# Attentions reordered at three places of a two-layer kernel, element 1's first shifted pair built in element 0's banks

## The chip, the cores and the metric

The kernel runs on the 8 cores of one Trainium2 chip. Each core computes two of the 16 batch elements and exchanges nothing with the others. The metric is the device time of the slowest core in microseconds (us). The engines of a core are named as in the profile: PE is the matrix engine TensorE, DVE is VectorE, ACT is ScalarE, POOL is GpSimd and SP is SyncE, which only issues DMAs here. Each engine runs its own program in order, and semaphores are all that ties them together.

## What is computed

For an image x of 96 channels and 16x16 pixels per element:

```python
x = x + row_lstm(x)                        # convolutional LSTM over the 16 rows, with skip weights
x = x + mix(group_norm(x))              # two 16x16 products of reflections, across and down
t = tokens(x)                              # 256 tokens of 96 channels
t = t + attention0(layer_norm(t))          # 6 heads of 16, causal softmax
t = t + experts0(layer_norm(t))            # 4 experts 96->384->96, gelu, top 2 by a softmax gate
t = t + attention1(layer_norm(t))
t = t + experts1(layer_norm(t))
return image(t)
```

Everything is in float32. Products that need it are split into a rounded high part and a low remainder, and three products of parts stand for one: high with high, low weight with high, high weight with low.

## The kernel before

A core holds both elements (element 0 and element 1) in SBUF from start to end. The first 45 us are the LSTM, the mixing and the first norm; they are not touched. After that come two layers, each with attention and experts for each of the two elements. There is no planner: the order on every engine is written out by hand, on PE from L878, on DVE from L1290, on ACT from L477. Small helper functions each issue one step and wait for the semaphores that the step needs.

PSUM has eight banks; element b owns banks 4b to 4b+3 (`own_bank`, L261). The same banks serve in turn: bank 0 of an element holds its tokens (TOK) and the gate, 2 the values V and the weighted values PV, 1 to 3 the queries and keys, 3 the transposed shift and the heads, and the six heads' scores come in three pairs in the banks (0,1), (2,3), (0,1) (`SCORES`, L265).

Attention of one element in one layer takes these steps.

- `transpose_tokens` (PE, L684) transposes the normalised tokens. ACT (`round_tokens`, L430) or DVE (`round_here`, L1176) rounds them to the high part, and DVE subtracts the remainder (`split_tokens`, L1181).
- `project_qk` (PE, L690), one for each of three pairs of heads. ACT rounds it in two instructions (`round_qk`, L435), DVE adds the low part (`split_qk`, L1186).
- `scores` (PE, L725), one for each pair. DVE takes block maxima (`reduce_scores`, L1192), and `make_shift` (L1198) lays them out. `transpose_shift` (PE, L751) turns them and ACT copies them (`copy_shift`, L451).
- `project_v` (PE, L714) and `copy_v` (ACT, L446) make the values. project_v waits for the second maximum, as its bank held scores.
- `shifted_scores` (PE, L758) computes each pair again, transposed, in eight products, and then subtracts the shift with two more. `exp` (ACT, L455), one for each head, reads the result.
- `weighted_values` (PE, L795), one for each three heads, then `copy_pv` (ACT, L460), `transpose_pv` (PE, L805), `normalise_heads` (DVE, L1206), `transpose_heads` (PE, L814), `copy_heads` (ACT, L465), `project_heads` (PE, L820) and `add_attention` (DVE, L1217).

The experts follow. `start_experts` (PE, L872) issues the first two hidden products and the gate's; `expert_hidden` and `expert_out` run over twelve chunks of 128 hidden units, with a gelu on ACT between them. `gate_steps` (L1223) are some fifteen small DVE instructions around one power on POOL (L342). `add_expert` (DVE) adds an expert's output, weighted, to the tokens. The second element's attention is finished among the first element's experts, and layer 1's first attention among layer 0's last experts.

Three more helpers matter. `keep_warm` (L541) issues products of zeros that nobody reads. `low_part` (L1024) makes the remainders of weights on DVE, ahead of their use. `round_b2` and `split_b2` (L1052, L1056) do the same for the experts' output bias of a layer. ACT loads its function table for the exponential or the gelu in `load_table` (L359).

At the three places that the diff touches the order on PE is this (0 and 1 are the elements). Layer 0: shifted pair 2 of 0, weighted values of 0 and scores of 1 in turn, transpose_pv(0), project_v(1), transpose_shift(1), transpose_heads(0), the shifted pairs of 1 with project_heads(0) after the first, weighted_values(1,0), four fillers, the tokens of 0, two fillers, the experts. Passage to layer 1: a pair of scores of 0 ahead of the output chunks 8, 9 and 10, project_v ahead of 11, then the shift, two shifted pairs, two fillers, the tokens of 1, the last shifted pair. Layer 1: the three project_qk of 1, weighted values of 0 and scores of 1 in turn, transpose_pv(0) ahead of the last scores, project_v(1), transpose_heads(0), a filler, transpose_shift(1), project_heads(0), the three shifted pairs.

Of the kernel before, what the change touches and what calls it, by code (L numbers as in the profile page):

```python
# [72 lines left out]
def build(nc, x_d, lstm_d, const_d, vecs_d, att_d, ffn_d, out_d):  # L73
    ctx = ExitStack()
    with ctx:
# [192 lines left out]
        def shifted_bank(b, j, a):  # L268
            return own_bank(0, HIDDEN[a]) if b and j == NJ - 1 else own_bank(b, SCORES[j][a])
# [88 lines left out]
        def _(act):  # L358
# [122 lines left out]
            for l in range(LAYERS):  # L481
# [18 lines left out]
                for h in range(NH):  # L500
                    exp(l, 1, h)
                load_table(2 * l + 2, ACT.Gelu)
                act.wait_ge(ffn_loaded[l], 16)
                for i in range(NI):
                    gelu(l, 0, i)
                    if i == 0:
                        copy_pv(l, 1)
# [12 lines left out]
                if l + 1 < LAYERS:  # L520
                    load_table(2 * l + 3, ACT.Exp)
                    copy_v(l + 1, 0)
                    copy_shift(l + 1, 0)
                    for h in range(NH):
                        exp(l + 1, 0, h)
                        if h == 3:
                            round_tokens(2 * l + 2, 1)
# [10 lines left out]
        def _(pe):  # L538
# [219 lines left out]
            def shifted_scores(l, b, j):  # L758

                pe.wait_ge(s_max[b], NJ * (l + 1))  # L760
# [4 lines left out]
                if j == 2 and b:  # L765
                    pe.wait_ge(exp_done[0], NH * (l + 1))
                    pe.wait_ge(pv_copied[0], l + 1)
# [12 lines left out]
                for half_block in range(2):  # L780
                    for a in range(2):
# [5 lines left out]
                           skip_group_check=True)  # L787
                if j == 0:
                    pe.wait_ge(shiftT_copied[b], l + 1)
                for a in range(2):  # L790
# [96 lines left out]
            for l in range(LAYERS):  # L887
                if l == 0:
# [10 lines left out]
                    shifted_scores(l, 0, 2)  # L899
                    weighted_values(l, 0, 0)  # L900
                    scores(l, 1, 1)
                    weighted_values(l, 0, 1)
                    scores(l, 1, 2)
                    transpose_pv(l, 0)
                    project_v(l, 1)
                    transpose_shift(l, 1)
                    transpose_heads(l, 0)
                    shifted_scores(l, 1, 0)
# [3 lines left out]
                else:  # L912
                    for j in range(NJ):
                        project_qk(l, 1, j)
                    weighted_values(l, 0, 0)
                    scores(l, 1, 0)
                    weighted_values(l, 0, 1)
                    scores(l, 1, 1)
                    transpose_pv(l, 0)
                    scores(l, 1, 2)  # L920
                    project_v(l, 1)
                    transpose_heads(l, 0)
                    keep_warm(HIDDEN[0], 1)
                    transpose_shift(l, 1)
                    project_heads(l, 0)
                    shifted_scores(l, 1, 0)
# [3 lines left out]
                keep_warm(TOK, (4, 1)[l])  # L930
# [7 lines left out]
                weighted_values(l, 1, 1)  # L938
                for i in range(NI):
                    if i == 1:  # L940
# [559 lines left out]
```

## Time and profile before

| what | us |
|---|---|
| median of 3 timed runs | 144.34 (144.22 to 144.4) |
| profiled execution | 144.98 |
| its span on the slowest core (core 7) | 143.2 |
| spans of the other cores | 141.7 to 142.4 |
| PE busy | 134.8 (94%) |
| DVE busy | 92.4 (65%) |
| ACT busy | 80.1 (56%) |
| POOL busy | 19.9 (14%) |

The span runs from the first to the last instruction of a core; what lies around it is in the execution's time as well. PE is counted as busy while a product of any kind runs, the fillers included, and the ends of its products are modelled, so its share says little on what it waits for. For that the timeline's brackets are of use: the number in a bracket is the idle time of the engine just before the row, and behind the arrow stands what ended it. The granted clock of PE was 1.000 on every core over the whole span.

### The profile page before, as it was taken

To read this page: it belongs to the slowest core of one execution; us is meant where nothing else is said; L and a number is where in the kernel's file an instruction comes from. 1 tells how busy PE (TensorE), PEld (TensorE's weight loads), DVE (VectorE), ACT (ScalarE), POOL (GpSimd) and SP (SyncE) were. 2 spreads that over 40 slices of the span, in tenths; PEclk is the share of its full clock that TensorE was granted. 3 is DMA by queue.
4 is the path that set the end of the run, shared out by engine and by line. 5 is a ranking of instruction groups with operands and counts; after the bars stand their busy time and mean duration, and the time that the engine had idled before them with its cause. 6 is when DMAs were issued, how large, how long until landed. Compare 5 with 4: busy or idle time off the path is not lost.

```text
span 143.2 us, 3641 instructions; the slowest of 8 cores (141.7 to 143.2 us)
## 1 busy us (share of the span) xinstructions
PE 134.8 (94%) x1417; PEld 111.5 (78%) x1417; DVE 92.4 (65%) x364; ACT 80.1 (56%) x224; POOL 19.9 (14%) x40
## 2 busy tenths in 40 slices
PE   6899999999898999999989999999999998999992
PEld 5577767776565888677789899989677768999991
DVE  3157767758798697594368967798277444843811
ACT  4034647777692748458454455783762765455442
POOL 7812000000013000001311050000100113014000
PEclk9999999999999999999999999999999999999999
DMA  3999991000000000000000000000000000000001
GB/s 82 182 293 310 305 368 52 7 0 5 0 0 0 2 5 0 0 5 0 0 0 5 0 0 2 5 0 2 0 5 0 0 5 0 0 0 5 0 0 55
DMA packets 1632, 6.08 MB, mean 42 GB/s; under 512 B 224, under 2 KB 656, under 8 KB 1360
## 3 DMA queue, kind: packets, MB, share of 16 engines
q1 hardware_dynamic: 1344, 5.58, 12.7%
q10 hardware_dynamic: 272, 0.28, 0.7%
q8 instruction: 11, 0.18, 0.6%
q14 instruction: 5, 0.04, 0.1%
HBM read 5.66 MB, written 0.20 MB: 41 GB/s over the span
## 4 chain that ended last, share of the span: by engine, by line
PE 71%; DVE 15%; ACT 5%; DMA 4%; issue 2%; POOL 1%; DVEq 0%
PE psum L867 14%; PE psum L544 9%; PE psum L848 5%; PE psum L579 5%; PE psum L801 4%; PE psum L852 4%; PE psum L849 4%; DMA image<-in_x 4%; DVE blk_max L1196 3%; PE psum L699 2%; ACT neg_high L442 2%; PE psum L776 2%; PE psum L561 2%; PE psum L737 2%; PE psum L700 1%
## 5 line engine op out<-in xcount | busy, mean ns | idle before, releaser
L544 PE MATMUL psum<-idle 128*128 128x512 f32 (+1 forms) x91 | 29.5, 442 | 1.2 <-DVE idle L991 1.2
L474 ACT ACTIVATE act_h<-psum,ffn_w 128x256 f32<-128x256 f32 x48 | 20.9, 471 | 16.9 <-PE psum L852 16.6
L867 PE MATMUL psum<-ffn_w,act_h 128*128 128x96 f32 x192 | 26.6, 272 | 0.0
L867 PEld LDWEIGHTS psum<-ffn_w,act_h 128*128 128x128 f32 x192 | 24.3, 191 | 0.1
L544 PEld LDWEIGHTS psum<-idle 128*128 128x128 f32 x91 | 16.9, 205 | 5.8 <-issue 1.8
L848 PE MATMUL psum<-xh,w_high 128*128 128x256 f32 x48 | 15.8, 329 | 0.3
L852 PE MATMUL psum<-xl,w_high 128*128 128x256 f32 x48 | 13.8, 287 | 0.2 <-DVE xl L1184 0.2
L336 POOL TENSOR_TENSOR ln_rstd<-ln_var,half_neg 128x2 f32<-128x2 f32 x8 | 5.6, 699 | 59.5 <-DVE ln_var L1168 59.2
L849 PE MATMUL psum<-xh,w_low 128*128 128x256 f32 x48 | 13.4, 280 | 0.0
L579 PEld LDWEIGHTS psum<-hid,lstm_w 112*48 112x48 f32 x240 | 9.4, 124 | 4.8 <-DVE hid L1118 4.4
L1196 DVE TENSOR_REDUCE blk_max<-psum 128x6 f32<-128x768 f32 x12 | 11.3, 952 | 2.7 <-PE psum L746 2.7
L442 ACT ACTIVATE neg_high<-psum,const 112x256 fp32r<-112x256 f32 x24 | 9.5, 477 | 4.3 <-PE psum L703 4.2
L457 ACT ACTIVATE probs_T<-psum 128x384 f32<-128x384 f32 x24 | 9.9, 497 | 3.3 <-PE psum L792 3.3
L579 PE MATMUL psum<-hid,lstm_w 112*48 112x32 f32 x240 | 11.2, 211 | 0.7 <-issue 0.3
L1281 DVE SCALAR_TENSOR_TENSOR tok<-psum,gate,tok 128x96 f32<-128x96 f32 x28 | 7.6, 313 | 5.1 <-PE psum L867 4.7
L1189 DVE TENSOR_TENSOR qk_split<-psum,neg_high 112x512 fp32r<-112x512 f32 x12 | 8.1, 689 | 4.0 <-ACT neg_high L442 3.8
L848 PEld LDWEIGHTS psum<-xh,w_high 128*128 128x128 f32 x48 | 9.1, 190 | 1.6 <-issue 1.5
L852 PEld LDWEIGHTS psum<-xl,w_high 128*128 128x128 f32 x48 | 9.0, 188 | 0.6 <-DVE xl L1184 0.4
L849 PEld LDWEIGHTS psum<-xh,w_low 128*128 128x128 f32 x48 | 9.1, 190 | 0.0
L342 POOL TENSOR_TENSOR g_exp<-euler,g_diff 128x8 f32<-128x8 f32 x4 | 6.5, 1636 | 18.4 <-DVE g_diff L1244 18.4
L384 ACT ACTIVATE zero_gf<-psum 112x32 f32<-112x32 f32 x16 | 3.2, 200 | 9.6 <-PE psum L579 5.9
L579 PE MATMUL psum<-hid,ws_mid 112*48 112x32 f32 x120 | 7.9, 209 | 0.0
(182 smaller groups left out, 282.5 us busy)
## 6 DMA issues: line engine op xcount, KB each, us to landing
ffn_w<-in_ffn SPq DMA_DIRECT2D x2, 1544.0 KB, 16.8
att_w<-in_att SPq DMA_DIRECT2D x2, 432.0 KB, 12.3
const<-in_const SPq DMA_DIRECT2D x1, 761.5 KB, 8.1
lstm_w<-in_lstm SPq DMA_DIRECT2D x1, 252.4 KB, 6.0
lstm_w<-in_lstm SPq DMA_DIRECT2D x1, 252.0 KB, 4.4
image<-in_x ACTq DMA_DIRECT2D x1, 192.0 KB, 5.4
out<-out_sb SPq DMA_DIRECT2D x1, 96.0 KB, 1.7
ws_mid<-in_lstm SPq DMA_DIRECT2D x1, 48.0 KB, 5.8
```

Source lines behind the costliest of these rows:

```text
L442: last = nc.scalar.activation(neg_high[:, b, j, a, :], own_bank(b, QK[j])[0:GM, a * T:(a + 1) * T], ACT.Copy, scale=neg)
L457: nc.scalar.activation(probs_T[:, b, h, :], shifted_bank(b, h // 2, h % 2)[:, 0:3 * HALF], ACT.Exp, scale=QK_SCALE[l]).then_inc(exp_done[b ...
L474: nc.scalar.activation(act_h[:, b, i % 4, :], hidden_out(b, i), ACT.Gelu, bias=part(ffn_w[l], FFN_AT, "b1")[:, i:i + 1]).then_inc(gelu_don ...
L544: mm(bank[at][:, 0:n], idle[:, 0:HALF], idle[:, 0:n], start=True, stop=True)
L579: last = mm(gate_out(r, q)[:, :, 0, :], taps[tap][:, q, :], hid[:, r, :, tap:tap + W], start=False, stop=tap == 2, skip_group_check=True)
L848: mm(out, w1_high[l][:, w], xh[:, cols], start=True, stop=False)
L849: mm(out, w1_low[l][:, w], xh[:, cols], start=False, stop=False)
L852: mm(out, w1_high[l][:, w], xl[:, cols], start=False, stop=True).then_inc(h_mm[b], 1)
L867: last = mm(out[:, t, :], act_h[:, b, i % 4, t * HALF:(t + 1) * HALF], part(ffn_w[l], FFN_AT, "w2")[:, i * C:(i + 1) * C], start=False, st ...
L1189: tt(qk_split[:, b, j, :, :].rearrange("p a t -> p (a t)"), own_bank(b, QK[j])[0:GM, :], neg_high[:, b, j, :, :].rearrange("p a t -> p (a ...
L1196: nc.vector.tensor_reduce(blk_max[:, b, 2 * j:2 * j + 2, :], pair, AX.X, ALU.max).then_inc(s_max[b], 1)
L1281: last = stt((last_tok if final else tok)[:, at, :], out[:, t, :], gate_scalar[:, at, e, :], tok[:, at, :], ALU.mult, ALU.add)
```

## The change

The weights' remainders, the bias and the tokens' rounding move on DVE and ACT; on PE the three places get another order. `shifted_scores` is split in two: `shifted_products` (eight products) and `subtract_shift` (two). The first shifted pair of either element now goes into element 0's banks 0 and 1, and the third pair of element 1 into its own banks 0 and 1; before, that one used banks 1 and 2 of element 0. `round_b2(1)` and both `split_b2` are moved, and `split_b2(l)` waits for its own layer's rounding alone.

```diff
         def shifted_bank(b, j, a):
-            return own_bank(0, HIDDEN[a]) if b and j == NJ - 1 else own_bank(b, SCORES[j][a])
+            return own_bank(0 if j == 0 else b, SCORES[j][a])
...
@@ ACT
                 for h in range(NH):
                     exp(l, 1, h)
+                if l == 0:
+                    copy_pv(l, 1)
                 load_table(2 * l + 2, ACT.Gelu)
...
-                    if i == 0:
+                    if i == 0 and l:
                         copy_pv(l, 1)
...
                     load_table(2 * l + 3, ACT.Exp)
+                    copy_shift(l + 1, 0)
                     copy_v(l + 1, 0)
-                    copy_shift(l + 1, 0)
                     for h in range(NH):
                         exp(l + 1, 0, h)
-                        if h == 3:
-                            round_tokens(2 * l + 2, 1)
...
@@ PE
             def shifted_scores(l, b, j):
-
-                pe.wait_ge(s_max[b], NJ * (l + 1))
+                shifted_products(l, b, j)
+                subtract_shift(l, b, j)
+
+            def shifted_products(l, b, j):
+
+                if j == 0 and b:
+                    pe.wait_ge(exp_done[0], NH * (l + 1))
+                else:
+                    pe.wait_ge(s_max[b], NJ * (l + 1))
...
+            def subtract_shift(l, b, j):
                 if j == 0:
                     pe.wait_ge(shiftT_copied[b], l + 1)
+                out = [shifted_bank(b, j, a) for a in range(2)]
...
                     shifted_scores(l, 0, 2)
+                    scores(l, 1, 1)
                     weighted_values(l, 0, 0)
-                    scores(l, 1, 1)
+                    scores(l, 1, 2)
                     weighted_values(l, 0, 1)
-                    scores(l, 1, 2)
+                    project_v(l, 1)
                     transpose_pv(l, 0)
-                    project_v(l, 1)
                     transpose_shift(l, 1)
+                    shifted_products(l, 1, 0)
                     transpose_heads(l, 0)
-                    shifted_scores(l, 1, 0)
+                    subtract_shift(l, 1, 0)
                     project_heads(l, 0)
                     shifted_scores(l, 1, 1)
                     shifted_scores(l, 1, 2)
                 else:
                     for j in range(NJ):
                         project_qk(l, 1, j)
-                    weighted_values(l, 0, 0)
+                    weighted_values(l, 0, 1)
                     scores(l, 1, 0)
-                    weighted_values(l, 0, 1)
+                    transpose_pv(l, 0)
                     scores(l, 1, 1)
-                    transpose_pv(l, 0)
                     scores(l, 1, 2)
                     project_v(l, 1)
+                    shifted_products(l, 1, 0)
                     transpose_heads(l, 0)
-                    keep_warm(HIDDEN[0], 1)
+                    project_heads(l, 0)
                     transpose_shift(l, 1)
-                    project_heads(l, 0)
-                    shifted_scores(l, 1, 0)
+                    subtract_shift(l, 1, 0)
                     shifted_scores(l, 1, 1)
                     shifted_scores(l, 1, 2)
                 weighted_values(l, 1, 0)
-                keep_warm(TOK, (4, 1)[l])
+                if l == 0:
+                    weighted_values(l, 1, 1)
+                    transpose_pv(l, 1)
+                keep_warm(TOK, (2, 1)[l])
                 transpose_tokens(2 * l + 1, 0)
...
                 start_experts(l, 0)
-                weighted_values(l, 1, 1)
+                if l:
+                    weighted_values(l, 1, 1)
                 for i in range(NI):
-                    if i == 1:
+                    if i == 1 and l:
                         transpose_pv(l, 1)
...
-                        if i in (8, 9, 10):
-                            scores(l + 1, 0, i - 8)
-                        if i == 11:
-                            project_v(l + 1, 0)
+                        if i == 8:
+                            scores(l + 1, 0, 0)
                     if i % 2 == 0 and i + 2 < NI:
                         expert_hidden(l, 1, i + 2)
                         expert_hidden(l, 1, i + 3)
+                    if i in (8, 9) and l + 1 < LAYERS:
+                        scores(l + 1, 0, i - 7)
                     expert_out(l, 1, i)
                 if l + 1 < LAYERS:
                     transpose_shift(l + 1, 0)
+                    project_v(l + 1, 0)
                     shifted_scores(l + 1, 0, 0)
                     shifted_scores(l + 1, 0, 1)
-                    keep_warm(NBANKS + HIDDEN[1], 2)
+                    shifted_scores(l + 1, 0, 2)
                     transpose_tokens(2 * l + 2, 1)
-                    shifted_scores(l + 1, 0, 2)
+                    weighted_values(l + 1, 0, 0)
...
@@ DVE, layer 0
                     low_part(0, 1, 3)
+                    round_b2(0)
                     reduce_scores(l, 1, 0)
                     reduce_scores(l, 1, 1)
+                    low_part(0, 1, 2)
                     reduce_scores(l, 1, 2)
                     make_shift(l, 1)
                     normalise_heads(l, 0)
-                    low_part(0, 1, 2)
-                    round_b2(0)
-                    round_b2(1)
-                    split_b2(0)
                 else:
+                    round_here(first, 1)
                     split_tokens(first, 1)
+                    low_part(1, 1, 3)
...
                 norm_stats(first + 1, 0)
+                if l == 0:
+                    split_b2(0)
                 norm_apply(first + 1, 0)
...
                 if l == 0:
+                    round_b2(1)
                     split_b2(1)
                     low_part(1, 0, 0)
...
                     reduce_scores(l + 1, 0, 0)
-                add_expert(l, 1, 2)
-                if l + 1 < LAYERS:
                     reduce_scores(l + 1, 0, 1)
-                    low_part(1, 1, 3)
                     reduce_scores(l + 1, 0, 2)
                     make_shift(l + 1, 0)
+                add_expert(l, 1, 2)
                 add_expert(l, 1, 3)
```

## Rows read from the trace of the kernel before

**Rows 1.** The page's chain that ended last, shares of the span by engine.
```profile
PE 71%; DVE 15%; ACT 5%; DMA 4%; issue 2%; POOL 1%; DVEq 0%
```
**Rows 2.** Timeline, layer 0: start us, length us, engine, line, operation, count, idle before.
```profile
65.13 1.64 ACT L457 ACTIVATE probs_T<-psum 128x384 f32<-128x384 f32 x4 [0.56 <-PE psum L792]
...
66.45 1.20 PE L544 MATMUL psum<-idle 128*128 128x512 f32 x4
...
67.49 0.38 PE L687 MATMUL psum<-const,ln_x 128*96 128x128 f32 x2
```
**Rows 3.** Timeline, layer 0, element 1's second weighted values among the first experts.
```profile
69.96 0.58 PEld L801 LDWEIGHTS psum<-probs_T,vals 128*32 128x32 f32 x12
...
70.45 1.64 POOL L342 TENSOR_TENSOR g_exp<-euler,g_diff 128x8 f32<-128x8 f32 x1 [4.07 <-DVE g_diff L1244]
70.74 0.19 PEld L848 LDWEIGHTS psum<-xh,w_high 128*128 128x128 f32 x1 [0.20 <-issue]
...
70.86 0.59 ACT L462 ACTIVATE pv_sb<-psum 96x512 f32<-96x512 f32 x1 [1.06 <-PE psum L801]
...
71.97 0.42 PEld L811 LDWEIGHTS psum<-const,pv_sb 96*128 96x128 f32 x4
...
73.29 0.15 DVE L1248 TENSOR_REDUCE g_sum<-g_exp 128x2 f32<-128x8 f32 x1
73.43 0.17 PEld L817 LDWEIGHTS psum<-const,heads 128*96 128x96 f32 x2 [0.57 <-DVE heads L1213]
```
**Rows 4.** Timeline, layer 0, the bias roundings on DVE and element 1's first expert.
```profile
62.87 0.61 DVE L1054 CAST b_high<-ffn_w 2x384 fp32r<-2x384 f32 x2
...
82.16 0.19 PEld L852 LDWEIGHTS psum<-xl,w_high 128*128 128x128 f32 x1 [0.45 <-DVE xl L1184]
```
**Rows 5.** Timeline, from layer 0's last expert to layer 1's projections of element 1.
```profile
97.03 0.19 PEld L720 LDWEIGHTS psum<-qkv_high,xh 128*128 128x128 f32 x1
...
97.70 0.53 PEld L867 LDWEIGHTS psum<-ffn_w,act_h 128*128 128x128 f32 x4
...
99.88 1.64 ACT L457 ACTIVATE probs_T<-psum 128x384 f32<-128x384 f32 x4 [0.53 <-PE psum L792]
...
101.42 0.17 PEld L687 LDWEIGHTS psum<-const,ln_x 128*96 128x96 f32 x2 [0.71 <-DVE ln_x L1173]
...
102.60 0.17 PEld L699 LDWEIGHTS psum<-xh,qkv_high 128*112 128x112 f32 x1 [0.19 <-issue]
```
**Rows 6.** Timeline, layer 1, roundings and second maximum of element 1.
```profile
103.67 2.30 ACT L442 ACTIVATE neg_high<-psum,const 112x256 fp32r<-112x256 f32 x6
...
107.05 0.19 PEld L737 LDWEIGHTS psum<-qk_split 48*128 48x128 f32 x2 [0.20 <-issue]
...
107.77 0.96 DVE L1196 TENSOR_REDUCE blk_max<-psum 128x6 f32<-128x768 f32 x1 [0.21 <-PE psum L746]
```
**Rows 7.** Timeline, layer 1, heads of element 0 and shift of element 1.
```profile
109.59 0.17 PEld L817 LDWEIGHTS psum<-const,heads 128*96 128x96 f32 x2
...
110.06 0.38 ACT L467 ACTIVATE heads_T<-psum 96x256 f32<-96x256 f32 x1
...
110.51 0.31 PEld L755 LDWEIGHTS psum<-const,shift 128*128 128x128 f32 x3 [0.57 <-DVE shift L1204]
...
110.79 0.53 PEld L823 LDWEIGHTS psum<-att_w,heads_T 97*128 97x128 f32 x4
...
111.10 0.49 ACT L453 ACTIVATE shift_T<-psum 128x384 fp32r<-128x384 f32 x1 [0.66 <-PE psum L755]
111.41 0.19 PEld L776 LDWEIGHTS psum<-qk_split 48*128 48x128 f32 x2
...
111.92 0.39 PE L792 MATMUL psum<-shift_T,neg_sel 64*128 64x384 f32 x2
...
112.34 2.41 ACT L457 ACTIVATE probs_T<-psum 128x384 f32<-128x384 f32 x6 [0.75 <-PE psum L792]
```
**Rows 8.** Busy time by stretch, core 7: PE, PEld, DVE, ACT, POOL, clock, DMA share, GB/s.
```profile
138.00:143.20 5.20, 2.59 (x21) 2.05 (x19) 1.08 (x4) 1.72 (x5) 0.00 (x0) 1.00 0.13 38
```

More of the change, by code:

```diff
@@ L764, in shifted_scores @@
                     pe.wait_ge(exp_done[b], NH * l + 2)
-                if j == 2 and b:
-                    pe.wait_ge(exp_done[0], NH * (l + 1))
-                    pe.wait_ge(pv_copied[0], l + 1)
                 def half(a, c):
@@ L1056, in split_b2 @@
             def split_b2(l):
-                dve.wait_ge(b2_rounded, LAYERS)
+                dve.wait_ge(b2_rounded, l + 1)
                 stt(b2_split[0:2, l, :, :].rearrange("p e d -> p (e d)"), b2_high[:, l, :].bitcast(F32),
```

## The prediction

> **What bounds the kernel now.** I read the page's chain of waits first: 71% of the span is TensorE (PE), 15% VectorE (DVE), 5% ScalarE (ACT) [rows 1]. So a step pays only if it shortens what PE waits for or what PE has to do on that chain. Then I read the timeline in the three places that the diff touches, and looked in each for the bracket that names what released PE, DVE or ACT. Stage A is layer 0 from element 1's scores to element 1's first expert (57 to 82 us), stage B the passage from layer 0's experts to layer 1 (97 to 103 us), stage C layer 1's attention of both elements up to the exponentials of element 1 (103 to 115 us). Outside them PE runs its experts one after the other, in an order that the diff leaves alone, so a delay at the end of a stage is carried to the end of the kernel. All times below stand on the clock of the profiled execution.
>
> **Stage A, up to the exponentials.** scores(1,1) and scores(1,2) go ahead of the weighted values, project_v ahead of transpose_pv, and element 1's first shifted pair is built in banks that are free earlier. That makes the maxima, and so the shift, earlier. But the four last exponentials, 65.13 to 66.77 [rows 2], follow shifted_scores(1,1), which still stands behind project_heads(0), and that behind copy_pv, the transposes, the normalising and copy_heads of element 0. weighted_values(0,1), which starts this head path, now comes after scores(1,2), and its transposes after project_v. The path gets later on PE by what it had to spare on DVE, where it used to queue behind the third maximum. I take nothing, with 0.3 us to either side.
>
> **Stage A, from there on.** Before, the tokens of element 0 were transposed at 67.49, after four filler products, and weighted_values(1,1) and transpose_pv(1) came later, among the experts. Now both stand ahead of the tokens. weighted_values(1,1) needs the last exponential: 66.77 plus 0.10 to start. From its start to copy_pv are 0.90 (69.96 to 70.86), the copy takes 0.59, the next wait 0.05, the transposes 0.42 [rows 3]; two fillers at 0.24 follow (1.20 for four, of which the last one's tail is not waited for) [rows 2]. That sum is 66.87 + 0.90 + 0.59 + 0.05 + 0.42 + 0.48 = 69.3; the parts overlap by about 0.1, so the tokens are transposed at 69.2 instead of 67.49: 1.7 us late, and the first hidden products of the experts with them.
>
> PE gets this back: 0.78 for the weighted values (69.96 to 70.74), about 0.4 for the transposes, 0.57 that it waited at 73.43 for the heads of element 1, which are now long normalised [rows 3]. Together 1.75, so PE reaches the third pair of hidden products when it did before. The table load, which now stands behind copy_pv, ends before the first gelu's product is there.
>
> The gate does not get it back. Its powers on POOL end at 72.09 (70.45 + 1.64); DVE took them up at 73.29, since it was waiting for the heads [rows 3]. With everything 1.7 later the powers end at 73.79 and DVE goes on at 73.83: 0.54 late. From there DVE has hardly a gap until it has split element 1's tokens, for which PE waits already at 82.16 (0.45 on the weight loads) [rows 4]. In this stretch stands one more instruction, round_b2(1), at half of 0.61 for two, 0.31 [rows 4]. It was hidden before under DVE's wait for the projection. 0.54 + 0.31 less about 0.1 of small gaps: I take **0.75 us**. The bounds: 0.2, if the shares of the gate lose nothing and round_b2 alone is paid; 1.1, if PE falls behind too by the 0.3 of the part above. split_b2(0), moved between the statistics and their use, lies under POOL's power; without this cover it would cost as much as the rounding.
>
> **Stage B.** project_v leaves its place before expert_out 11, so the last expert output ends 0.67 earlier (97.03 to 97.70), and the tokens of element 1 are normalised 0.67 earlier, at about 100.75 instead of 101.42 [rows 5]. But the same 0.67 stand now between transpose_shift and shifted_scores(0,0), whose products therefore start as before; only its subtraction no longer waits for the copy of the shift, which brings the exponentials from 99.88 to some 99.73. shifted_scores(0,2) has moved ahead of the tokens' transposes and needs two exponentials: 99.73 + 2 x 0.41 (1.64 for four), plus 0.10, is 100.65. The transposes and shifted_scores(0,2) together took 1.18 (101.42 to 102.60) and do so in the other order: 101.83. Then weighted_values(0,0), 0.78, which now fills the time in which DVE rounds and splits the tokens: 102.61, and one more wait of about 0.1 between groups: project_qk(1,0) starts at 102.7, not 102.60. The 0.67 are lost in front of the pair. I take **+0.1 us**; bounds -0.3 (the pair does not wait for the exponentials) and +0.3 (the rounding on DVE, which ACT did before, is late). low_part(1,1,3), which moves into layer 1, lies under DVE's wait for the roundings that start at 103.67.
>
> **Stage C.** PE has 0.78 less to do between project_qk and scores(1,1). What limits here is ACT and DVE: six roundings from 103.67 to 105.97, their three splits, then the maxima; the second maximum waited 0.21 for PE [rows 6], and that is the most that the missing work can bring. It is used up, as transpose_pv(0) now stands ahead of scores(1,1) and its copy_pv behind the roundings: 105.97 + 0.10 + 0.59 + 0.42 = 107.08, where scores(1,1) started at 107.05. So the second maximum ends at 108.73 as before.
>
> Now the order behind it. project_v waits for this maximum: 108.80, and 0.67 make 109.47. The products of the shifted pair follow, 0.51 (111.41 to 111.92): 109.98. transpose_heads(0) starts there, before at 109.59; copy_heads 0.47 later, for 0.38, project_heads 0.07 after that, at 110.90, for 0.62 [rows 7]. That is as before: what the warm product took, the products take. But transpose_shift(1), which started at 110.51 and whose copy ran while PE projected the heads, now comes behind project_heads: 110.90 + 0.62 = 111.52. The copy comes 0.59 after it, takes 0.49, and the subtraction starts at 112.62 where it started at 111.92. The work moved ahead of the shift, 0.51, is less than what the shift loses, 1.0. The six exponentials start 0.7 late, and with them weighted_values(1,0) and the transposes of the tokens, which stand behind the third. I take **+0.7 us**; bounds 0 (the head path turns out short enough to hide under the third maximum) and +0.9.
>
> Nothing in the diff touches a DMA, SP's queue or POOL's order.
>
> **The sum.** 0.75 + 0.1 + 0.7 = 1.55 us. The profiled execution took 144.98 for a span of 143.2, that is 1.78 around it, and would take 146.53; the median of the timed runs before is 144.34, so I forecast 144.34 + 1.55 = **145.9 us**, with 145.3 to 146.6 as this case's own range.
>
> **The rivals.**
> Only one of the two delays is real. For: each hangs on one queue order (the gate's powers in A, the projection ahead of the shift in C), and a gap of a few tenths that I don't see would take it up. Against: in both rows DVE or PE waits visibly. 144.34 + 0.75 = 145.1.
> Both are taken up: the gate's delay by gaps on DVE before 82.16, the shift's by a head path that ends under the third maximum. What round_b2 costs less the small gaps is about what stays: 144.5.
> Faster: PE's order is the bound, so the 0.67 that leave the last expert reach the tokens of element 1, and the 0.21 in C are gained too. This decides at one point: shifted_scores(0,2) must be done when the tokens are normalised, at 100.75, so two exponentials by 99.9, where I have 100.55. Then 144.34 - 0.67 - 0.21 = 143.5, if A and C lose nothing. For: PE has 71% of the chain [rows 1]. Against: the copy of the shift and project_v stand ahead of that pair.
> The clock falls. In the last 5.2 us of the span, with PE busy for 2.59, the granted clock was still 1.00, the level of 2.4 GHz [rows 8]; the new waits of 0.4 and 0.9 us around weighted_values(1,1) are shorter than what stands idle there, so I give it little. If PE fell to 1.2 GHz for the stretch from the tokens' transposes to 73.5, its 4.3 us would need up to as much again; I take half, 2 us: 147.9.
> The Trainium skill's page "TensorE: Matmul & The Clock Gate", section "Part 1: The HAM clock gate (the "warmup" mystery)", says that the array's clock is halved after idle time and restored by sustained work; by that rule the removal of two fillers ahead of a wait speaks for this last rival, and the row with 1.00 speaks against it.
>
> **Chances.** Forecast 0.55, one delay alone 0.20, both taken up 0.08, faster 0.12, clock 0.05. A measurement of this kernel tells about 0.2% (0.3 us) from no change. So faster by over 0.2%: 0.12; within: 0.08; slower: 0.80. The range leaves out the faster case, the clock and the far end of the first: 144.1 to 146.8.
>
> **What would show it.** In A: element 0's tokens transposed at about 69.2, DVE's first sum of the gate's powers about 0.5 later, a wait of PE for the split tokens that grows from 0.45 to over 1 us. In B: shifted_scores(0,2) waiting for ACT near 100.6 after the times of A are taken off, the projections no earlier than before. In C: the shift's transposes directly behind project_heads, and the exponentials 0.7 later against the roundings. I am wrong if PE reaches element 1's first expert no later than before, or if the heads of layer 1 are copied well before the third maximum ends.

## The result, and the profile after

The changed kernel takes **150.8 us** (median of 4 executions, 148.96 to 151.33) where the kernel before took 144.37 (4 executions, 144.22 to 144.97). The ratio is 1.0357, with a 95% interval of 1.0262 to 1.0452; it leaves out the two longest executions, the profiled one (151.33) among them, as the ratios below leave out executions that are far longer than the others. The forecast of 145.9 has the right sign and a quarter of the size, and its range to 146.8 misses the time. The page of the slowest core, core 2 (its span, busy times, granted clock over the span, and the chain that ended last):

```profile
span 149.5 us, 3629 instructions; the slowest of 8 cores (145.1 to 149.5 us)
PE 139.4 (93%) x1412; PEld 115.5 (77%) x1412; DVE 92.5 (62%) x365; ACT 80.0 (54%) x223; POOL 20.1 (13%) x40
PEclk9999999999999999999999999999955557999999
PE 70%; DVE 15%; ACT 8%; issue 2%; POOL 2%; DVEq 0%; ACTq 0%
```

The chain (the fourth line) reads almost as before [rows 1], and would alone mislead: PE still holds 70% of it, but of a longer span. The third line tells it. For some four of the forty slices PE had half its clock, 1.2 GHz instead of 2.4; before, that line has no such place. The spans and mean clocks of the cores:

```profile
core 0: 145.1 us, clock 0.974
core 1: 146.1 us, clock 0.973
core 2: 149.5 us, clock 0.941
core 3: 147.1 us, clock 0.964
core 4: 147.0 us, clock 0.962
core 5: 148.0 us, clock 0.974
core 6: 147.1 us, clock 0.965
core 7: 147.5 us, clock 0.963
```

No core is spared (before, every core's mean was 1.00). The fall lies in stage C on all of them, and it begins and ends at different times. Busy time by stretch on core 2 (PE, PEld, DVE, ACT, POOL, granted clock, DMA share, GB/s):

```profile
105.00:107.00 2.00, 1.86 (x24) 1.49 (x24) 1.84 (x4) 0.64 (x2) 0.00 (x0) 1.00 0.00 0
107.00:109.00 2.00, 1.59 (x13) 1.45 (x13) 1.97 (x5) 0.00 (x0) 0.00 (x0) 0.72 0.00 0
109.00:111.00 2.00, 2.00 (x12) 1.42 (x12) 0.54 (x3) 0.33 (x1) 0.00 (x0) 0.50 0.00 0
115.00:120.00 5.00, 5.00 (x33) 3.26 (x31) 0.83 (x3) 3.74 (x8) 0.00 (x0) 0.50 0.00 0
120.00:125.00 5.00, 5.00 (x28) 3.81 (x28) 1.08 (x5) 1.37 (x3) 1.64 (x1) 0.50 0.01 3
125.00:130.00 5.00, 4.59 (x42) 4.43 (x42) 3.20 (x18) 2.12 (x6) 0.00 (x0) 1.00 0.00 0
```

PE is busy for all of 115 to 125, and the same work takes longer there: twelve products of the weighted values, below, take 1.50, where twelve of the same shape took 0.85 in stage A (at 65.32, further down).

```profile
116.88 1.50 PE L808 MATMUL psum<-probs_T,vals 128*32 128x256 f32 x12
```

On core 2 the low stretch lasts from 107.9 to 125, on core 0 from 110 to 117; whichever core stays low longest sets the time.

To compare times between traces I set the first token transposes of element 1 in layer 0 to the same moment (46.38 on the clock of the rows before); nothing ahead of them is changed. For core 2 above that means adding 1.20. The timeline of stage A on core 2 (start us, length us, engine, line, operation, count, idle before and its releaser):

```profile
63.62 1.64 ACT L457 ACTIVATE probs_T<-psum 128x384 f32<-128x384 f32 x4 [0.74 <-PE psum L799]
...
65.32 0.85 PE L808 MATMUL psum<-probs_T,vals 128*32 128x256 f32 x12 [0.30 <-ACT probs_T L457]
...
66.87 0.55 PE L818 MATMUL psum<-const,pv_sb 96*128 96x96 f32 x4 [0.70 <-ACT pv_sb L462]
...
67.75 0.38 PE L687 MATMUL psum<-const,ln_x 128*96 128x128 f32 x2
...
72.38 0.16 DVE L1260 TENSOR_REDUCE g_sum<-g_exp 128x2 f32<-128x8 f32 x1 [1.03 <-POOL g_exp L342]
...
81.45 0.19 PEld L859 LDWEIGHTS psum<-xl,w_high 128*128 128x128 f32 x1 [1.31 <-DVE xl L1196]
```

The tokens are transposed at 67.75, or 68.95 on the clock of before, 1.46 late [rows 2]; PE now waits 1.31 for the split tokens where it waited 0.45 [rows 4]. The same view and core at the passage to layer 1, stage B:

```profile
98.84 1.64 ACT L457 ACTIVATE probs_T<-psum 128x384 f32<-128x384 f32 x4 [0.49 <-PE psum L799]
...
99.85 0.39 PE L780 MATMUL psum<-qk_split 48*128 48x256 f32 x2 [0.42 <-ACT probs_T L457]
...
100.68 0.42 PE L687 MATMUL psum<-const,ln_x 128*96 128x128 f32 x2
```

The third shifted pair waits for ACT, and the tokens behind it with it [rows 5]. Stage C is shown on core 5, where the clock held longest (to 113 us):

```profile
105.09 2.30 ACT L442 ACTIVATE neg_high<-psum,const 112x256 fp32r<-112x256 f32 x6 [1.25 <-PE psum L703]
...
110.12 0.31 PE L720 MATMUL psum<-qkv_high,xh 128*128 128x96 f32 x1 [0.41 <-DVE blk_max L1208]
...
112.42 0.69 PE L830 MATMUL psum<-att_w,heads_T 97*128 97x96 f32 x4 [0.47 <-ACT heads_T L467]
112.83 0.48 PEld L755 LDWEIGHTS psum<-const,shift 128*128 128x128 f32 x3
112.94 0.77 PE L755 MATMUL psum<-const,shift 128*128 128x128 f32 x3
...
113.75 0.49 ACT L453 ACTIVATE shift_T<-psum 128x384 fp32r<-128x384 f32 x1 [1.38 <-PE psum L755]
...
114.29 0.69 PE L799 MATMUL psum<-shift_T,neg_sel 64*128 64x384 f32 x2 [0.58 <-ACT shift_T L453]
```

Three waits of PE end here within 4.2 us, for the maximum (0.41), the heads (0.47) and the shift (0.58), and the filler of 0.24 that stood between the transposes of the heads and of the shift is gone. In the kernel before, PE's only wait over 0.1 us between 103 and 114 was 0.25, for the shift, on core 7:

```profile
110.52 0.55 PE L755 MATMUL psum<-const,shift 128*128 128x128 f32 x3 [0.25 <-DVE shift L1204]
```

This is the stretch in which the clock falls, and it does not take all three waits. On cores 2, 3, 4, 6 and 7 the clock falls behind the first of them alone, and ahead of the place where the filler stood; on cores 0, 1 and 5 it falls after two of them, ahead of the third. On core 2 it falls at 107.9, as the first wait ends:

```profile
107.90 0.45 PE L720 MATMUL psum<-qkv_high,xh 128*128 128x96 f32 x1 [0.41 <-DVE blk_max L1208]
```

That wait is new: before, project_v started at 108.91, right behind the last scores, with transpose_pv(0) ahead of them.

### The profile page after: what moved, and what is told of

It reads as the page before. It is cut to its first block, busy times and chain, and to the rows that moved or that the text cites. A ratio compares the mean times of both kernels' runs of the same rounds, so it can differ in the third digit from the quotient of the medians.

```text
span 149.5 us, 3629 instructions; the slowest of 8 cores (145.1 to 149.5 us)
## 1 busy us (share of the span) xinstructions
PE 139.4 (93%) x1412; PEld 115.5 (77%) x1412; DVE 92.5 (62%) x365; ACT 80.0 (54%) x223; POOL 20.1 (13%) x40
## 4 chain that ended last, share of the span: by engine, by line
PE 70%; DVE 15%; ACT 8%; issue 2%; POOL 2%; DVEq 0%; ACTq 0%
PE psum L544 12%; PE psum L874 11%; PE psum L579 5%; PE psum L855 4%; PE psum L808 4%; PE psum L859 3%; PE psum L856 3%; ACT neg_high L442 3%; PE psum L799 2%; PE psum L780 2%; PE psum L789 2%; ACT probs_T L457 2%; PE psum L830 2%; PE psum L699 1%; DVE qkv_low L1043 1%
## 5 line engine op out<-in xcount | busy, mean ns | idle before, releaser
L544 PE MATMUL psum<-idle 128*128 128x512 f32 (+1 forms) x86 | 28.6, 452 | 1.2 <-DVE idle L1003 1.2
L874 PE MATMUL psum<-ffn_w,act_h 128*128 128x96 f32 x192 | 26.1, 273 | 0.0
L544 PEld LDWEIGHTS psum<-idle 128*128 128x128 f32 x86 | 16.4, 211 | 5.5 <-issue 1.6
L855 PE MATMUL psum<-xh,w_high 128*128 128x256 f32 x48 | 16.4, 342 | 0.1
L855 PEld LDWEIGHTS psum<-xh,w_high 128*128 128x128 f32 x48 | 9.6, 200 | 1.5 <-issue 1.4
L859 PEld LDWEIGHTS psum<-xl,w_high 128*128 128x128 f32 x48 | 9.5, 197 | 1.4 <-DVE xl L1196 1.3
L856 PEld LDWEIGHTS psum<-xh,w_low 128*128 128x128 f32 x48 | 9.6, 201 | 0.0
L808 PE MATMUL psum<-probs_T,vals 128*32 128x256 f32 (+1 forms) x96 | 8.1, 381 | 0.3 <-ACT probs_T L457 0.3
```

The lines of the kernel that those rows point to most:

```text
L544: mm(bank[at][:, 0:n], idle[:, 0:HALF], idle[:, 0:n], start=True, stop=True)
L808: last = mm(own_bank(b, PV)[VD * j:VD * (j + 1), g * T + k * HALF:(g + 1) * T], vals[:, TB * b + k, h, :], probs_T[:, b, h, k * T:T + k * ...
L855: mm(out, w1_high[l][:, w], xh[:, cols], start=True, stop=False)
L856: mm(out, w1_low[l][:, w], xh[:, cols], start=False, stop=False)
L859: mm(out, w1_high[l][:, w], xl[:, cols], start=False, stop=True).then_inc(h_mm[b], 1)
L874: last = mm(out[:, t, :], act_h[:, b, i % 4, t * HALF:(t + 1) * HALF], part(ffn_w[l], FFN_AT, "w2")[:, i * C:(i + 1) * C], start=False, st ...
```

## The experiments

The first theory was that the clock falls in stage C because the change leaves PE with more short waits and one filler less there, and that the schedule without it costs what I had summed. The rivals: the new order costs that time by itself; or the changes of A or B bring the fall. Each kernel is the one before or after with the edit shown. A ratio is to the kernel before, timed on the same chip in turn.

**One part at a time.** The three parts of the diff, each put alone into the kernel before:

```diff
                 # e1: layer 0 as after, of which above all
                 weighted_values(l, 1, 0)
-                keep_warm(TOK, (4, 1)[l])
+                if l == 0:
+                    weighted_values(l, 1, 1)
+                    transpose_pv(l, 1)
+                keep_warm(TOK, (2, 1)[l])
                 # e2: the passage to layer 1 as after, of which above all
                     transpose_shift(l + 1, 0)
+                    project_v(l + 1, 0)
                     shifted_scores(l + 1, 0, 0)
                     shifted_scores(l + 1, 0, 1)
-                    keep_warm(NBANKS + HIDDEN[1], 2)
+                    shifted_scores(l + 1, 0, 2)
                     transpose_tokens(2 * l + 2, 1)
-                    shifted_scores(l + 1, 0, 2)
+                    weighted_values(l + 1, 0, 0)
                 # e3: layer 1 as after, with weighted_values(1,0,0) at its old place
                     transpose_heads(l, 0)
-                    keep_warm(HIDDEN[0], 1)
-                    transpose_shift(l, 1)
                     project_heads(l, 0)
+                    transpose_shift(l, 1)
```

> The kernel before with stage A's part of the change alone (layer 0: scores ahead, first shifted pair in element 0's banks, second weighted values of element 1 ahead of the tokens, bias steps moved). Theory 1 (each stage has its own schedule cost and the clock falls only for stage C's waits): the clock stays at 1.00 and the time is 0.4 to 0.8 above the kernel before, about 144.9, from element 1's split tokens being half a us late. Rival (the clock falls because the whole change has fewer fillers): also clock 1.00, no difference here. Rival 2 (stage A starts the fall): clock below 1.00 and 147 or more.

> The kernel before with stage B's part alone (passage to layer 1: two pairs of scores and the last expert outputs ahead, project_v behind the shift, third shifted pair ahead of the tokens, first weighted values of layer 1 ahead of the projections). Theory 1: clock 1.00 and no difference, 144.2 to 144.5: what leaves the last expert is lost in front of the shifted pair. Rival (the work that leaves layer 1 is a gain there): 143.6 to 144.0. Rival 2 (its two fillers kept the clock up): clock below 1.00 from 105 us on.

> The kernel before with stage C's part alone (layer 1: the products of element 1's first pair ahead, project_heads ahead of the transposed shift, no filler). Theory 1: the order of the shift costs 0.7 and its three new waits make the clock fall to 1.2 GHz near 110 us for 6 us or more on most cores: 147 to 150. Rival (the fall needs the lesser work of stage B too, since weighted_values of element 0 still fills PE here): clock 1.00 and 145.0.

A alone: 145.32, ratio 1.0034 [0.9994, 1.0074]; aligned, layer 1 starts 0.49 late. In nine of its ten executions every core was at 0.996 or more; in one, of 146.18, two cores stood at 0.987 and 0.988.

B alone: 144.13, 0.9986 [0.9948, 1.0024]. The interval can't tell it from no change, but aligned, layer 1's experts start 0.40 early, which speaks for the rival's gain, against the theory's no difference. Two of its eleven executions stand apart: 164.45, the profiled one, at full clock on every core and with core 5 some 21 us late before stage A begins, and 156.24, with one core at 0.908. So B lost the clock once; where, is not recorded.

C alone: **151.01, 1.0412** [1.0336, 1.0489], as slow as the whole change and above its expected range. All eight cores fall in all four executions; the longest, 165.55, has a core at 0.852. Core 3 of the profiled one, by stretch:

```profile
107.00:109.00 2.00, 1.42 (x18) 1.22 (x18) 1.97 (x5) 0.23 (x1) 0.00 (x0) 1.00 0.00 0
109.00:111.00 2.00, 1.53 (x14) 1.21 (x11) 0.51 (x3) 0.48 (x2) 0.00 (x0) 0.73 0.00 0
111.00:113.00 2.00, 1.42 (x7) 1.02 (x8) 1.19 (x6) 0.49 (x1) 0.27 (x1) 0.50 0.00 0
```

All cores fall there between 108.5 and 111.5. So the loss is C's, and neither A nor B is needed for it.

**Is it the clock or the order?** Fillers (products with zeros, the keep_warm of the kernel) are put into C's waits: in front of project_v, behind transpose_heads, behind transpose_shift.

```diff
                     scores(l, 1, 2)
+                    keep_warm(HIDDEN[1], 2)     # e7; 1 in e4
                     project_v(l, 1)
                     shifted_products(l, 1, 0)
                     transpose_heads(l, 0)
+                    keep_warm(HIDDEN[1], 2)
                     project_heads(l, 0)
                     transpose_shift(l, 1)
+                    keep_warm(HIDDEN[1], 3)     # e7; 2 in e4
                     subtract_shift(l, 1, 0)
```

e4 has five of them in the whole changed kernel, e7 seven in C alone.

> The changed kernel with five fillers of 512 columns in stage C: one ahead of project_v, two after transpose_heads, two after transpose_shift, all into a bank of element 0 that is free there. Theory 1: the clock stays at 1.00 on all cores, and what is left is the schedule, 0.5 + 0 + 0.7, and some 0.1 that the fillers overrun: 145.4 to 145.8. Rival (the clock falls for another reason than PE's waits in C): clock below 1.00 as in the changed kernel, 148.9 or more.

> Stage C's part alone on the kernel before, with seven fillers of 512 columns: two ahead of project_v, two after transpose_heads, three after transpose_shift. Here weighted_values of element 0 still stands between the projections and the scores. If PE's lack of work in stage C is the cause: clock 1.00 on all cores, and the schedule alone is left, 0.7 plus up to 0.3 that the fillers overrun: 145.0 to 145.5. If the fall has another cause than too little work on PE: 148 or more.

e4 missed: 149.72 (145.91 to 153.13), ratio 1.0149 [1.0053, 1.0246]. In one of its four executions every core kept the clock, in the others two or four cores lost it. In the profiled one three of them, cores 0, 2 and 7, lost it in C, although the fillers had closed the waits there: from 102.5 to the fall PE had no wait over 0.15 us. Core 2 by stretch:

```profile
106.00:108.00 2.00, 2.00 (x21) 1.43 (x20) 1.88 (x4) 0.00 (x0) 0.00 (x0) 1.00 0.00 0
108.00:110.00 2.00, 2.00 (x15) 1.89 (x14) 1.64 (x6) 0.33 (x1) 0.00 (x0) 0.59 0.00 0
```

So PE's waits, as the profile shows them, are not the whole condition. The fourth, core 5, lost the clock elsewhere, around A's wait for the split tokens:

```profile
78.00:82.00 4.00, 2.89 (x26) 2.68 (x25) 3.46 (x10) 1.25 (x4) 0.00 (x0) 1.00 0.00 0
82.00:88.00 6.00, 6.00 (x41) 6.00 (x41) 3.79 (x21) 2.54 (x6) 2.33 (x2) 0.72 0.00 0
```

The clock fell there after PE had been idle for 1.1 of 4 us. So A's longer wait is a second place of risk, which the whole change shows on no core of the profiled execution. In e7 the clock held, at 0.996 or more on every core in every execution. The time missed its range: 145.94, ratio 1.0108 [1.0082, 1.0134], for 145.0 to 145.5; aligned, the tokens of layer 1 come 1.4 late, fillers included. The same order with PE given more to do costs 1.5 us instead of 6.5: the order is the smaller part.

**The filler that was removed.** The kernel before without its one filler in layer 1, nothing else changed:

```diff
                     transpose_heads(l, 0)
-                    keep_warm(HIDDEN[0], 1)
                     transpose_shift(l, 1)
```

> The kernel before, with nothing but the one filler product after transpose_heads in layer 1 left out. Theory 1a (that filler keeps the clock up in stage C): the clock falls near 110 us and the time is 147 or more. Theory 1b (the fall comes from the longer waits that the new order makes, the filler alone is too little to matter): clock 1.00, 144.3 to 144.5.

The ten executions fall in two groups: five at 144.14 to 144.56 (ratio 0.999 [0.9971, 1.0008]) with every core at 0.996 or more, five at 147.22 to 149.86, each with one or two cores at 0.951 to 0.973 and the rest at full clock. Of the 72 executions of the kernel before that were run beside the experiments, none had a core under 0.996. Neither theory has it whole: one product of 0.24 us decides whether a core is at risk, and PE's one wait there grows from 0.25 to 0.49 without it. The kernel before thus stands at the edge, and the change removes that product and adds waits ahead of it and behind it.

**The shift's transposes ahead of the heads' projection**, in C alone, without fillers, to see whether the late shift is what brings the fall:

```diff
+                    transpose_shift(l, 1)
                     project_heads(l, 0)
-                    transpose_shift(l, 1)
```

> Stage C's part alone on the kernel before, but with the transposed shift ahead of project_heads as it was; still no filler. Theory 1b (the order of shift and heads makes the waits): the clock stays at 1.00 or falls on few cores, and the schedule costs nothing, 144.1 to 144.8. Theory 1a (the missing filler): falls as in e3, but with 0.7 less of schedule, 148 to 150.

148.57, ratio 1.0284 [1.0248, 1.032]: faster than C alone by some 1.8 us (the ratios differ by 1.3% of 144.4), but five to eight cores still fall, to 0.963 to 0.976 (one core to 0.889 in the longest execution, 159.55). Where the shift stands sets a part of the price, and not whether the clock falls. The profiled execution says more. Ahead of the fall PE has a single wait over 0.11 us in C, the 0.58 for the second maximum, and all eight cores fall after it; cores 1, 2, 5 and 7 fall ahead of the place of the removed filler. Core 7, by stretch:

```profile
108.00:109.00 1.00, 0.45 (x4) 0.46 (x5) 0.97 (x4) 0.00 (x0) 0.00 (x0) 1.00 0.00 0
109.00:110.00 1.00, 1.00 (x10) 0.91 (x9) 0.97 (x3) 0.33 (x1) 0.00 (x0) 0.56 0.00 0
```

So several waits are not needed, and on these cores the missing filler, which comes later, can't be what brings the fall.

**The whole change at full clock.** The changed kernel with twelve fillers: e7's seven, one ahead of transpose_pv(0), one ahead of the third shifted pair of stage B, three in front of A's wait for the split tokens:

```diff
+                    keep_warm(NBANKS + HIDDEN[1], 3)   # ahead of start_experts(l, 1), l == 0
...
+                    keep_warm(NBANKS + HIDDEN[1], 1)
                     shifted_scores(l + 1, 0, 2)
                     transpose_tokens(2 * l + 2, 1)
```

> The changed kernel, whole, with 12 fillers of 512 columns at the waits where PE now stands idle: three ahead of element 1's first expert in layer 0, one ahead of the third shifted pair of element 0 in layer 1, one ahead of transpose_pv, two ahead of project_v, two after transpose_heads, three after the transposed shift. If the changed kernel's loss is the schedule (A +0.5, B -0.2, C +0.7) plus a clock that falls for want of work on PE: clock 1.00 on all cores, 145.5 to 146.2 with what the fillers overrun. If the clock falls for another reason: 148 or more.

**145.56, ratio 1.0069** [1.0033, 1.0105], every core at 0.996 or more. This is the forecast's case, the whole change at full clock, with a time of its own (fillers included). Its core 7 in stage C (L566 is the filler, L777 the shift's transposes, L825 the subtraction; 1.04 is to be added), and by stretch:

```profile
103.01 2.30 ACT L462 ACTIVATE neg_high<-psum,const 112x256 fp32r<-112x256 f32 x6 [1.25 <-PE psum L725]
...
109.68 0.71 PE L566 MATMUL psum<-idle 128*128 128x512 f32 x2
...
110.39 0.69 PE L856 MATMUL psum<-att_w,heads_T 97*128 97x96 f32 x4
...
110.91 0.49 PE L777 MATMUL psum<-const,shift 128*128 128x128 f32 x3
...
111.44 0.49 ACT L473 ACTIVATE shift_T<-psum 128x384 fp32r<-128x384 f32 x1 [1.10 <-PE psum L777]
```

```profile
107.00:109.00 2.00, 2.00 (x20) 1.62 (x18) 1.88 (x5) 0.00 (x0) 0.00 (x0) 1.00 0.00 0
109.00:111.00 2.00, 2.00 (x17) 1.49 (x18) 0.74 (x3) 0.71 (x2) 0.00 (x0) 1.00 0.00 0
111.00:113.00 2.00, 2.00 (x21) 1.59 (x21) 1.19 (x6) 0.98 (x3) 0.51 (x1) 1.00 0.00 0
```

From the roundings to the copy of the shift are 8.43 us here and were 7.43 before [rows 6, 7]. Of the 6.4 us by medians (150.8 - 144.4) the schedule and the fillers are 145.56 - 144.42 = 1.1, and the rest, **4 to 5 us, is the clock**: 150.8 - 145.56 = 5.2 by medians, 4.2 by the ratios (1.0357 less 1.0069).

**Which term of A, and can A and B be kept?** e8 is A alone with weighted_values(1,1), copy_pv(1) and transpose_pv(1) back among the experts and four fillers ahead of the tokens as before. e10 is that with B. e11 is B alone with the tokens ahead of the third pair, and weighted_values(1,0,0) at its old place; e12 is e11 with A as in e8.

```diff
                 # e8, e10, e12: the kernel before's order at the end of layer 0's attention
                 weighted_values(l, 1, 0)
-                if l == 0:
-                    weighted_values(l, 1, 1)
-                    transpose_pv(l, 1)
                 ...
                 # e11, e12
+                    keep_warm(NBANKS + HIDDEN[1], 1)
+                    transpose_tokens(2 * l + 2, 1)
                     shifted_scores(l + 1, 0, 2)
-                    transpose_tokens(2 * l + 2, 1)
-                    weighted_values(l + 1, 0, 0)
```

(e11 and e12 also have two fillers instead of one in layer 1, e12 three instead of four ahead of the tokens of layer 0.)

> Stage A's part alone on the kernel before, but with the second weighted values of element 1, its copy and its transposes back among the experts and four fillers ahead of the tokens. If the half us of e1 comes from the tokens being late (gate's powers): 0.0 to 0.2 above before, which is the bias rounding, 144.3 to 144.7. If it comes from the bias rounding and the other DVE moves: 0.4 above, as e1.

> The change without its two costly parts: stage C's order as before (with its filler), and the second weighted values of element 1 in layer 0 back among the experts; the rest of A and all of B stay. If the losses are those two parts alone: 144.0 to 144.3, a little below before, as e2 and e8. If the parts that stay cost something together: 144.6 or more.

> Stage B's part alone on the kernel before, but with the tokens of element 1 transposed ahead of the third shifted pair, weighted_values after the projections as before, and a second filler in layer 1. My sum says that the 0.67 which leave the last expert are lost because the pair stands ahead of the tokens; then they are gained here: 143.6 to 143.9. If something else uses them up (DVE's or ACT's order): 144.2 to 144.4.

> e11 together with stage A's part with the weighted values late, and three fillers instead of four ahead of the tokens of layer 0, which were normalised about 0.4 us before PE took them up. Expected another 0.2 below e11: 143.4 to 143.8 with the clock at 1.00. If the filler held the clock: a fall on some cores, 147 or more in those executions.

e8: 144.28, 0.9995 [0.9959, 1.0031], against 1.0034 of A with the late tokens. The intervals overlap; the aligned times are the firmer evidence: layer 1 starts 0.1 early in e8, and 0.49 late in e1. So what can be seen of A's cost is the late tokens, not the moves on DVE. e10: 143.68, 0.9971 [0.9936, 1.0007], by its median below the range expected. e11: 143.76, 0.9952 [0.993, 0.9974]. Its stage B on core 4 (0.60 to be added):

```profile
100.18 0.42 PE L709 MATMUL psum<-const,ln_x 128*96 128x128 f32 x2 [0.25 <-ACT probs_T L477]
...
102.42 1.94 ACT L462 ACTIVATE neg_high<-psum,const 112x256 fp32r<-112x256 f32 x5
```

The tokens are transposed at 100.78 where they were at 101.42, and the roundings start at 103.02 for 103.67 [rows 5, 6]: the 0.67 that the change saves ahead of the last expert output are there to be had, once the pair does not stand in front of the tokens. **e12: 143.52, 0.9949** [0.992, 0.9979], every core at 0.996 or more, is faster than both kernels, than the one before by 0.5%.

## Why the prediction was wrong, and where it was right

**The step that failed is the rival "the clock falls"**: its chance (0.05), its place (A) and its price (2 us). The runs showed a fall in C, on every core and in every execution of the changed kernel, worth 4 to 5 us. The step has three faults. First, I took [rows 8] as evidence that idle time does little. But the clock falls some time after PE stops, and on core 7 the records ended first. Core 3 of the same trace stopped earlier:

```profile
138.00:140.00 2.00, 1.08 (x7) 0.54 (x6) 0.54 (x2) 0.88 (x3) 0.00 (x0) 1.00 0.06 19
140.00:142.00 2.00, 0.00 (x0) 0.00 (x0) 0.00 (x0) 0.00 (x0) 0.00 (x0) 0.91 0.27 79
142.00:143.20 1.20, 0.00 (x0) 0.00 (x0) 0.00 (x0) 0.00 (x0) 0.00 (x0) 0.50 0.00 0
```

There it is at 0.50 once PE has been idle long enough, so that the row I chose said nothing. Second, I looked at the longest new waits, those of A, and gave the clock no term in C. The waits around weighted_values(1,1) came out at 0.30 and 0.70, the one for the split tokens at 1.31 on the weight loads, and the clock stayed at 1.00 behind them on all eight cores of the profiled execution; in C one wait of 0.41 preceded the fall on five cores, and one of 0.58 on all eight in e6. The length of a wait alone thus does not tell where the clock falls. In C I priced each wait as time lost and the removed filler as time won ("what the warm product took, the products take"), and did not ask what that product was for. e5 answers it. Third, I bounded the price by the stretch of the wait. The low clock stays on well beyond it, 7 to 17 us, on core 2 through ten microseconds in which PE is fully busy, which no row of before could have told.

The Trainium skill's page "TensorE: Matmul & The Clock Gate", section "Part 1: The HAM clock gate (the "warmup" mystery)", which the prediction weighed against [rows 8], spoke for that rival, and the runs agree with its direction: 0.50 in C as changed, 1.00 with fillers in its waits (seven in e7; e9, with twelve in the whole kernel). The same page's section "A second HAM failure mode: psum-queue depth-cycling" tells of a kernel whose clock toggles because PE idles briefly but often between groups of matmuls; that is nearer to stage C (0.41, 0.47 and 0.58 us) than a long idle stretch, though here it is one fall per execution and not a toggling, and in e6 it follows a single wait.

**A: cause right, size somewhat high.** The tokens came at +1.46 (I had 1.7), the first sum of the gate's powers at 72.38 + 1.20 = 73.58, 0.29 late (I had 0.54), and PE's wait for the split tokens ends at 82.65, 0.49 late for 0.75. The mis-sized term is the one I set to nothing: the last exponentials start 0.31 earlier (63.62 + 1.20 = 64.82 against 65.13 [rows 2]), as the earlier shift does reach them. That was at the edge of the bound I gave.

**B: cause right, a little cheaper.** The pair waits for the exponentials 0.42, at 99.85 + 1.20 less A's 0.49 = 100.56 (I had 100.6), and the 0.67 are lost in front of it; the roundings start 0.41 late, of which 0.49 came from A: -0.1, where I had +0.1. What I left out is that the weighted values that leave C are worth something there: B alone starts layer 1's experts 0.40 early.

**C: the schedule's cost is about right.** On core 5 the shift's transposes stand directly behind project_heads; from the roundings to the copy of the shift are 8.66 there, its last part already at half clock, and 8.43 in e9, so 1.0 more than before, as worked out. In e9 the tokens of layer 1 come 1.21 late, 0.37 of them from A and B, which leaves 0.84 for 0.7, with the fillers' part in it. One small part was wrong: of the 0.21 that the second maximum waited, I had all used up by transpose_pv(0). On core 5 project_v starts 5.03 behind the roundings (110.12 - 105.09), where I had 5.13 (108.80 - 103.67), so 0.1 is won.

So the sum of the three, 0.49 - 0.1 + 0.84 = 1.2, answers e9's 1.1, for 1.55 forecast. The rest of the result is the one mechanism that I gave a twentieth.

**Still open:** what in C's order brings the fall. It does not need the second and third wait (e6, and five cores of the changed kernel), and closing the waits with five fillers did not prevent it (e4), so the kind of products ahead of it may count as well; that was not tried. Nor were C's order with its old filler kept, or with transpose_pv(0) back ahead of the last scores, which would take away the wait for the maximum. Open too are why a core loses the clock in some executions and not in others (e4, e5, once each in e1 and e2), and what sets the length of the low stretch on each core.

## What to carry to other kernels

Where an edit removes a filler or lets PE wait more often, price the clock apart from the schedule, and take the price from how long the clock stays low, not from the length of the wait. Read the granted clock on every core and in every execution: a single core with a mean of 0.95 cost 5.5 us in e5, since the slowest core sets the time. A copy of the changed kernel with fillers in its new waits separates the two costs in one run, if there are enough of them for every core to keep the clock: e9's twelve were, e4's five were not.

## What the runs showed of the hardware

The clock halved with no single wait in C above 0.6 us, on five cores after one of 0.41, and on three cores of e4 after none above 0.15; a wait of 1.1 us of PE in A left it at 1.00 on all eight cores of the changed kernel's profile. It came back only 7 to 17 us later in that profile, with PE busy all the time on core 2 from 115 to 125. Other executions had cores that stayed low longer: a mean of 0.852 over 163.8 us in e3 is, as an estimate, 48 us at half clock. One 512-column filler of 0.24 us more or less made the difference between 0 of 72 and 5 of 10 executions with a fallen core. Fillers cost little where PE waits anyway: e9's twelve, some 2.9 us of products, and the schedule together add 1.1 us.
